# One tile of every sixteenth group of a graph kernel's gathers fetched row by row from two other engines, with the loops unrolled by two turns

### What is the reference?

```python
# layer 0 (GAT, 4 heads of 24), edges extended by one loop per node
h = (x @ W).reshape(N, 4, 24)
e = leaky_relu(a_src[src] + a_dst[dst], 0.2)
e = exp(e - segment_max(e, dst)[dst])
out = segment_sum(e / segment_sum(e, dst)[dst] * h[src], dst)
x = layernorm(x + ln_g * normalize(x + out @ proj_W.T + proj_b) + ln_b)
# layer 1 (8 heads of 12)
K, V, Q = (x @ W + b for each)
E = edge_attr @ We + be
score = exp(clip((K[src] * Q[dst] / sqrt(12) * E).sum(-1), -5, 5))
h = segment_sum(V[src] * score, dst) / (segment_sum(score, dst) + 1e-6)
x = layernorm(x + h)
```

### What does the change do?

Of every sixteenth group (the last of each pair of turns) GpSimd fetches three tiles and not four. The 128 rows of the fourth are fetched by 128 DMAs of one row each: 50 from ScalarE, 5 in each of slots 4 to 13 of the 16, and 78 from SyncE, 7 in each of slots 5 to 14 and 8 in slot 15. Both engines read the row numbers into registers from `idx_row`, which two DMAs fill at the start of each phase. Such a group lies in a place of its own, in the other phase's accumulator tensor, and VectorE waits for the three gathers and for all 128 rows. So that the sixteenth group is known when the code is made, loops are unrolled to two turns a pass. Beside that, SyncE and not TensorE releases the first four buffers of phase 0, an early Exp stands in ScalarE's stream, `ln_b` is read from PSUM, and q's split into three bf16 parts goes straight from PSUM, without ScalarE's fp32 copy of q.

```diff
+FETCH = 2 * RING
+ROWS = 16 * P
+TWO = 16 * (2 * QUAD - 1)
+BY_ACT = {i: (5 * (i - 4), 5 * (i - 4) + 5) for i in range(4, 14)}
+BY_SP = {i: (50 + 7 * (i - 5), 57 + 7 * (i - 5) + (i == 15)) for i in range(5, 16)}
...
-        turn(0, range(first, RING), lambda n: n >= 0, False)
-        turn(1, range(RING), lambda n: True, False)
-        with eng.Fori(LAG, z.NIT - 1) as it:
-            turn(it, range(RING), lambda n: True, True)
-        turn(z.NIT - 1, range(RING + last), lambda n: n < RING, True)
+        turn(0, 0, 0, range(first, RING), lambda n: n >= 0, False)
+        turn(1, 0, 1, range(RING), lambda n: True, False)
+        if z.NPAIR > 2:
+            with eng.Fori(1, z.NPAIR - 1) as m:
+                for odd in range(2):
+                    turn(eng.snap(m * 2 + odd), m, odd, range(RING), lambda n: True, True)
+        turn(z.NIT - 2, z.NPAIR - 1, 0, range(RING), lambda n: True, True)
+        turn(z.NIT - 1, z.NPAIR - 1, 1, range(RING + last), lambda n: n < RING, True)
...
+def fetch_rows(eng, regs, lanes, m, place, table, idx_row, rows_in):
+    a, b = lanes
+    eng.reg_load(regs[0:b - a], idx_row[0:1, bass.ds(m * P + a, b - a)])
+    for n in range(b - a):
+        at = eng.snap(regs[n], min_val=0, max_val=table.shape[0] - 1)
+        eng.dma_start(place[a + n:a + n + 1, QUAD - 1, :], table[bass.ds(at, 1), :]).then_inc(rows_in, 16)
+
+def load_fetched(eng, z, d, idx_row, idx_row_in):
+    head = (z.NPAIR - 1) * FETCH * GE
+    eng.dma_start(idx_row[0:1, 0:(z.NPAIR - 1) * P].rearrange("o (m p) -> o m p", p=P),
+                  d.src[0:head].rearrange("(o m g p j) -> o m g p j", o=1, g=FETCH, p=P, j=QUAD)[:, :, FETCH - 1, :, QUAD - 1],
+                  allow_slow_non_contiguous=True).then_inc(idx_row_in, 16)
+    eng.dma_start(idx_row[0:1, (z.NPAIR - 1) * P:z.NPAIR * P],
+                  d.src[z.E - GE:z.E].rearrange("(o p j) -> o p j", o=1, j=QUAD)[:, :, QUAD - 1],
+                  allow_slow_non_contiguous=True).then_inc(idx_row_in, 16)
...
# gpsimd, both phases (here phase 0)
-                for j in range(QUAD):
-                    pool.indirect_dma_start(got[:, g % RING, j, :], None, d.T0,
+                by_rows = g % FETCH == FETCH - 1
+                to = s.place[0] if by_rows else got[:, g % RING, :, :]
+                for j in range(QUAD - by_rows):
+                    pool.indirect_dma_start(to[:, j, :], None, d.T0,
...
# sync, both phases (here phase 0), at the end of slot()
+            i = RING * odd + k
+            if i in BY_SP:
+                if i == min(BY_SP):
+                    if isinstance(it, int) and it == 0:
+                        sp.wait_ge(s.idx_row_in, 32)
+                        sp.wait_ge(s.t0_stored, 16 * s.t0_parts)
+                    sp.wait_ge(msg_done, p * z.G + m * FETCH + RING)
+                    held(sp, s.nobody)
+                fetch_rows(sp, row_regs, BY_SP[i], m, s.place[0], d.T0, s.idx_row[0], s.rows_in[0])
...
# scalar, phase 0: before the loop, in its first slot, and at the end of slot() (phase 1: the same fetch, no warm)
+        act.wait_ge(s.x_kept, RING)
+        load_fetched(act, z, d, s.idx_row[0], s.idx_row_in)
+            if isinstance(it, int) and it == 0 and k == 0:
+                act.activation(warm[:, :], s.eps[0:1, 0:1], ACT.Exp).then_inc(own_exp, 1)
+                fetch_rows(act, row_regs, BY_ACT[i], m, s.place[0], d.T0, s.idx_row[0], s.rows_in[0])
...
# first buffers of phase 0
+        sp.sem_inc(dst_done, FEED)
-        pe.sem_inc(dst_done, FEED)
...
# vector, both phases (here phase 0)
+                by_rows = odd and k == RING - 1
+                rows = s.got_x[:, k, :, :] if early else s.place[0] if by_rows else got[:, k, :, :]
+                elif k == RING - 1:
+                    dve.wait_ge(gathered[k], p * (z.NPAIR * TWO - 64) + m * TWO + 64 + 48 * odd)
+                    if by_rows:
+                        dve.wait_ge(s.rows_in[0], p * (z.NPAIR * ROWS) + m * ROWS + ROWS)
...
# q's split, phase 0, ScalarE then VectorE
-                act.activation(q_t[:, :, 0, :], ps_q, ACT.Copy, scale=1.0 / float(np.sqrt(D1)))
-                act.activation(q[:, :, :], ps_q, ACT.Copy, scale=1.0 / float(np.sqrt(D1))).then_inc(q_copied, 1)
-                act.wait_ge(q_split, wi * 3 + 3)
+                act.activation(q_t[:, :, 0, :], ps_q, ACT.Copy, scale=1.0 / float(np.sqrt(D1))).then_inc(q_copied, 1)
+                act.wait_ge(q_split, wi * 3 + 4)
-                dve.tensor_tensor(q_t[:, :, 1, :], q[:, :, :], q_t[:, :, 0, :], ALU.subtract).then_inc(q_split, 1)
-                dve.tensor_tensor(q_r[:, :, :], q[:, :, :], q_t[:, :, 0, :], ALU.subtract).then_inc(q_split, 1)
+                for part in (q_t[:, :, 1, :], q_r):
+                    dve.scalar_tensor_tensor(out=part, in0=ps_q, scalar=1.0 / float(np.sqrt(D1)), in1=q_t[:, :, 0, :],
+                                             op0=ALU.mult, op1=ALU.subtract).then_inc(q_split, 1)
```

More of the change, by code:

```diff
@@ L58, in sizes @@
     z.MASKED = z.G * GE - n_edges
+    z.NPAIR = z.NIT // 2
     z.NPASS = -(-n_nodes // WIN) + 1
     z.NPAD = z.NPASS * WIN
-    assert n_nodes % CW == 0 and z.G % RING == 0 and z.MASKED > 0 and z.NIT == z.NW + 1 and z.NIT >= 4
+    assert n_nodes % CW == 0 and z.G % RING == 0 and z.MASKED > 0 and z.NIT == z.NW + 1 and z.NIT >= 4 and z.NIT % 2 == 0
     assert z.NPAD < 1 << 15 and z.G <= 2 * P
@@ L405, in vector @@
         dve.memset(s.attr_t[D:D + 1, :, :], 1.0).then_inc(s.ones_set, 1)
-        dve.memset(s.acc[0][:, :], 0.0).then_inc(s.ones_set, 1)
+        dve.memset(s.acc[0][0:ACC0, :], 0.0).then_inc(s.ones_set, 1)
         dve.memset(s.eps[:, :], EPS).then_inc(s.ones_set, 1)
@@ L616, in turns, with turn @@
         windows = eng.snap(p * z.NW)
-        def turn(it, slots, has, with_node):
+        def turn(it, m, odd, slots, has, with_node):
             at = eng.snap(base + it * RING)
@@ L626, in turn @@
                     own(k, it, at, done)
-                slot(k, it, p, at, rd, lambda c, k=k: has(k + c))
+                slot(k, it, p, at, rd, lambda c, k=k: has(k + c), m, odd)
                 if with_node and k < RING:
                     node(k, it - LAG, at + k, wi)
-        turn(0, range(first, RING), lambda n: n >= 0, False)
-        turn(1, range(RING), lambda n: True, False)
-        with eng.Fori(LAG, z.NIT - 1) as it:
-            turn(it, range(RING), lambda n: True, True)
-        turn(z.NIT - 1, range(RING + last), lambda n: n < RING, True)
+        turn(0, 0, 0, range(first, RING), lambda n: n >= 0, False)
[6 more added lines that the diff above has]
+        turn(z.NIT - 1, z.NPAIR - 1, 1, range(RING + last), lambda n: n < RING, True)
         at = eng.snap(base + z.G)
@@ L703, in edge_phase0 @@
     ps_inv = [ps_t, ps_k[0]]
+    ln_b = ps_c[0:NP, P:P + D]
+    q_r = ps_k[0][0:NP, 2 * D:2 * D + HALF * D].rearrange("q (h e) -> q h e", e=D)
     ps_q = ps_t[0:NP, CW:CW + HALF * D].rearrange("q (h e) -> q h e", e=D)
@@ L714, in edge_phase0 @@
     inv_dev = [sb(f"inv_dev_{n}_", [NP, HALF]) for n in range(2)]
+    warm = sb("warm", [1, 1])
     x1_w = sb("x1_w", [NP, HALF, D])
     kv = sb("kv", [NP, HALF, 2 * D])
-    q = sb("q", [NP, HALF, D])
-    q_r = sb("q_r", [NP, HALF, D])
     q_t = sb("q_t", [NP, HALF, 3, D], BF16)
@@ L764, in sync @@
         regs = [sp.alloc_register(f"row_at0_{k}") for k in range(RING)]
+        row_regs = [sp.alloc_register(f"fetch0_{n}") for n in range(RING)]
         cuts = sorted({0, z.NW // 2, z.NW})
+        sp.sem_inc(dst_done, FEED)
         sp.wait_ge(split_done, 3)
@@ L776, in sync, with slot @@
         sp.wait_ge(d_stored, 16 * (len(cuts) - 1) * len(bands(NP)))
-        def slot(k, it, p, base, rounds, has):
+        def slot(k, it, p, base, rounds, has, m, odd):
             if k == 0:
@@ L790, in scalar, with slot @@
         act.wait_ge(s.rel_copied, 2)
+        act.wait_ge(s.ones_set, 5)
         act.wait_ge(prep, 6)
         act.activation(own_e[:, :, :], own_s[:, :, :], ACT.Exp).then_inc(own_exp, 1)
-        def slot(k, it, p, base, rounds, has):
+        row_regs = [act.alloc_register(f"fetch0a_{n}") for n in range(RING)]
+        act.wait_ge(s.x_kept, RING)
+        load_fetched(act, z, d, s.idx_row[0], s.idx_row_in)
+        def slot(k, it, p, base, rounds, has, m, odd):
+            if isinstance(it, int) and it == 0 and k == 0:
+                act.activation(warm[:, :], s.eps[0:1, 0:1], ACT.Exp).then_inc(own_exp, 1)
             act.wait_ge(score_done, base + (k + PAR + 1))
@@ L799, in slot @@
             act.activation(msg[:, k % PAR, :, D:ACC0], sc_c[:, k % PAR, :, :], ACT.Exp).then_inc(exp_kept, 1)
+            i = RING * odd + k
+            if i in BY_ACT:
+                if i == min(BY_ACT):
+                    if isinstance(it, int) and it == 0:
+                        act.wait_ge(s.idx_row_in, 32)
+                        act.wait_ge(s.t0_stored, 16 * s.t0_parts)
+                    act.wait_ge(msg_done, p * z.G + m * FETCH + RING)
```

(84 more changed lines are left out.)

### What did one profiled run look like?

The page is one execution under the profiler, slowest core; times in us unless marked ns, Lnnn a source line. Parts: engine busy times, 40 slices in busy tenths (PEclk is TensorE's granted clock), DMA queues, the critical chain, the costliest instruction groups (busy, mean ns, idle before and its releaser), DMA issues.

```text
span 2129.9 us, 37316 instructions
## 1 busy us (share of the span) xinstructions
PE 1484.5 (70%) x8315; PEld 1361.6 (64%) x8315; DVE 1413.3 (66%) x4402; ACT 530.8 (25%) x1476; POOL 1576.7 (74%) x1669
## 2 busy tenths in 40 slices
PE   7554444444444444444469999999999999999997
PEld 6554444444444443444468888888888888888887
DVE  5676666666666566566566677776777677676776
ACT  3123222222222223223221222222222222222222
POOL 7677777777777777777567777777777777777775
PEclk8555555555555555555555555555555555555555
DMA  7443333333333333333255555655556555555553
GB/s 168 81 85 75 81 73 75 79 74 75 80 74 75 79 74 73 80 75 73 59 143 150 151 148 150 150 149 151 147 151 151 146 152 151 147 151 151 147 152 93
DMA packets 234066, 241.70 MB, mean 113 GB/s; under 512 B 101087, under 2 KB 206847, under 8 KB 234015
## 3 DMA queue, kind: packets, MB, share of 16 engines
q0 software_dynamic: 66560, 126.07, 25.8%
q1 hardware_dynamic: 154130, 103.22, 19.4%
q10 hardware_dynamic: 13325, 11.89, 1.8%
HBM read 227.04 MB, written 13.96 MB: 113 GB/s over the span
## 4 chain that ended last, share of the span: by engine, by line
POOL 30%; issue 11%; DVE 4%; DMA 3%; PE 2%; POOLq 0%; DVEq 0%; ACT 0%; ACTq 0%
POOL room_t L1138 30%; DMA room_t<-T,idx 3%; DVE got L1272 1%; DVE got L1268 1%; DVE msg L1304 1%; DVE sc_a L1275 1%; PE bank L1227 1%; PE bank L1237 0%; DVE hot L1289 0%; POOLq L1135 0%; PE bank L1213 0%; DVE acc L1300 0%; DVE hot_t L1286 0%; POOLq L1136 0%; DVE y L1334 0%
## 5 line engine op out<-in xcount | busy, mean ns | idle before, releaser
L1138 POOL DMA_INDIRECT room_t<-T,idx x832 | 786.8, 946 | 275.6 <-issue 248.0
L759 POOL DMA_INDIRECT got<-T,idx x800 | 757.7, 947 | 249.8 <-issue 238.6
L873 PE MATMUL bank<-hot,msg 128*100 128x40 f32 x1664 | 323.0, 370 | 479.9 <-DVE msg L997 475.7
L873 PEld LDWEIGHTS bank<-hot,msg 128*100 128x100 f32 x1664 | 293.0, 282 | 496.0 <-DVE msg L997 491.7
L1227 PE MATMUL bank<-w_e,attr_t 97*128 97x96 f32 x1664 | 414.0, 431 | 12.9 <-DVE got L1272 9.7
L1227 PEld LDWEIGHTS bank<-w_e,attr_t 97*128 97x128 f32 x1664 | 375.1, 330 | 30.2 <-issue 29.9
L1237 PE MATMUL bank<-hot,msg 128*104 128x40 f32 x1664 | 326.9, 372 | 37.6 <-DVE msg L1304 33.2
L1237 PEld LDWEIGHTS bank<-hot,msg 128*104 128x104 f32 x1664 | 306.9, 290 | 66.4 <-DVE msg L1304 65.6
L1268 DVE TENSOR_TENSOR got<-room_t,bank 128x384 f32<-128x384 f32 x208 | 114.6, 551 | 226.5 <-DMA room_t<-T,idx 225.8
L1213 PE MATMUL bank<-cst,room_e 128*96 128x128 f32 x832 | 222.0, 423 | 6.3 <-ACTq L1165 4.4
L1171 ACT ACTIVATE bank<-sc_c 128x32 f32<-128x32 f32 x208 | 41.8, 201 | 689.9 <-DVE sc_c L1279 619.9
(11 more groups left out here) (163 smaller groups left out, 1748.4 us busy)
## 6 DMA issues: line engine op xcount, KB each, us to landing
dst_b<-REL SPq DMA_DIRECT2D x416, 120.0 KB
room_e<-in_edge_attr_dram SPq DMA_DIRECT2D x208, 192.0 KB
room_t<-T,idx POOLq DMA_INDIRECT x832
got<-T,idx POOLq DMA_INDIRECT x800
win<-QT SPq DMA_DIRECT2D x208, 22.5 KB
T<-kv ACTq DMA_DIRECT2D x25, 168.0 KB
win<-DT SPq DMA_DIRECT2D x208, 1.9 KB
QT<-q_t ACTq DMA_DIRECT2D x25, 126.0 KB
```

What stands on the lines that cost most here:

```text
L759: pool.indirect_dma_start(got[:, g % RING, j, :], None, d.T0, bass.IndirectOffsetOnAxis(ap=s.idx[:, g, j:j + 1], axis=0)).then_inc(gathere ...
L873: ins = pe.matmul(ps_acc[0:ACC0, 0:WIN], msg[:, n % PAR, j, :], hot[:, n % HOTS, j, :], start=(j == 0), stop=(j == QUAD - 1))
L1138: pool.indirect_dma_start(got[:, g % RING, j, :], None, d.T1, bass.IndirectOffsetOnAxis(ap=s.idx[:, g, j:j + 1], axis=0)).then_inc(gathere ...
```

### How fast was the old version?

| | |
|---|---|
| median of 3 runs | 2131.84 us (2131.09 to 2132.08) |
| the profiled execution | 2131.73 us, span 2129.9 us |
| PE busy | 1484.5 us (70%) |
| VectorE (DVE) busy | 1413.3 us (66%) |
| ScalarE (ACT) busy | 530.8 us (25%) |
| GpSimd (POOL) busy | 1576.7 us (74%) |
| granted TensorE clock | 0.5 of full speed from the second fortieth of the span on |
| mean DMA rate | 113 GB/s |

### What did the forecast say?

The prediction took GpSimd's issue of indirect DMAs to bound both phases: 2131.8 - 33 (spared gathers) + 3 (phase 0 start) + 2 (phase 1 end) - 1 (q split) = 2103 us, range 2092 to 2124.

### Did it help?

Change in run time: +7.8%.

The changed kernel takes 2299.26 us (median of 4 runs, 2290.38 to 2301.99) and the kernel before 2131.47 us: a ratio of 1.078, 95% interval 1.0758 to 1.0804. It is 168 us slower. The span of its profiled execution is 2288.4 us.

The account below looks back on a forecast made before the run.

Parts of the forecast that it names:

- What the spared gathers are worth: GpSimd, both phases: 13 gathers fewer in each, at 1.26 us in phase 0 and 1.28 us in phase 1, save 33 us.
- What a slot with rows costs SyncE: SyncE, both phases: about 0.55 us a DMA, 5.4 us a row slot, 69 us against 79 us for sixteen groups.
- The lead of SyncE: SyncE's row slots: a lag of some 5 us, covered by its lead of three to four groups.
- The rival named: SyncE, phase 1: a row above 0.7 us, say 0.75, gives 84 us over 80; about 2155 us; slower had 0.09.
- The small terms: Net 3 us lost starting phase 0, 2 us lost ending phase 1, about 1 us gained by the shorter q split.
- net 3 us: Start of phase 0: SyncE's row slots slow VectorE's catching up, earlier buffer release helps; net 3 us lost, an estimate.
- The 2 us at the end of phase 1: Phase 1: TensorE, 93% busy, follows the faster gathers only just; 2 us lost at the end.

### Why was the prediction wrong: SyncE's register loads were left out?

**What the spared gathers are worth: right.** The prediction took GpSimd for the binding engine and 26 gathers at 1.26 and 1.28 us for 33 us. With ScalarE's 50 rows alone beside the three gathers the kernel took 2099.3 us, 32 us under the 2130.9 us of before. With all row DMAs, but the registers loaded once in a phase, it took 2102.4 us, where 2103 us had been forecast for the change itself. In phase 1 that kernel was 16.1 us shorter from the first to the last gather (16.6 us forecast). Some 6 us of the gain belong to the other parts of the change: with the fetch taken out altogether the kernel took 2125.0 us.

**What a slot with rows costs SyncE: the step that failed.** The prediction priced a row at the 0.55 us at which SyncE's other DMAs follow each other, had 5.4 us for a slot with seven rows, and 69 us of SyncE's time for sixteen groups, against the 79 us that they take. The row DMAs were cheaper than that, 2.78 us for seven. What the sum left out is the `reg_load` that reads the row numbers, 1.64 us in most slots and 16.3 us in sixteen groups. A slot with rows measured 6.44 us in phase 1, against the 5.0 us in which GpSimd fetches a group, and SyncE's work in sixteen groups (the time they take less SyncE's waits) was some 84.5 us and not 69.

This is the main cause of the whole outcome. With the same DMAs and the registers loaded once, SyncE's slot fell to 4.67 us and the kernel from 2299.3 to 2102.4 us: without the loads it is 197 us faster. With SyncE's 78 rows alone the kernel took 2293.7 us (one run), with ScalarE's alone 2099.3 us, so it is SyncE's loads that count and not ScalarE's, although ScalarE's took 1.29 us each in the median. With loads widened to whole fours, which SyncE made in 0.69 or 0.91 us and with which every row was fetched as in the change, the kernel took 2132.9 us.

**How a slow SyncE slows the rest.** SyncE also loads the destination indices, the table window and, in phase 1, the edge attributes of every group. VectorE waited 417 us for table windows, so its messages came late, and GpSimd, which may refill a buffer only after them, waited 194 us for messages where it had waited 16 us. SyncE's own waits for a free buffer fell from 1337 us to 144 us. So the work taken off the binding engine made another one binding.

**The lead of SyncE: the second step that failed.** The prediction let the lag in the slots with rows, put at 5 us, be covered by a lead of three to four groups. The lag is 11 x (6.44 - 5.0) = 16 us in sixteen groups of phase 1. The traces show two losses:

- In phase 1 the mean itself was too high. SyncE's work of 84.5 us in sixteen groups exceeds the 78.7 us in which they pass with the registers loaded once, and it waited 3.9 us on top, so they took 88.4 us.
- In phase 0 the mean would have fitted: some 75 us of work, against 78.7 us with the registers loaded once. Still sixteen groups took 82.7 us, with 7.6 us in which SyncE waited for a free buffer. It may load only four groups ahead, so it stood still before the eleven slots with rows, and in them it fell behind by more than this lead.

No run gave SyncE a longer lead, so what the limit costs is read from these waits and not from an experiment.

**The rival named.** The prediction's strongest way to slower was SyncE setting the pace in phase 1 once a row costs over 0.7 us: at 0.75 us it had 84 us for sixteen groups, and 2155 us in all. The engine, the way and nearly the price were right: SyncE's work in sixteen groups of phase 1 rose from 29 to 84.5 us, which is 0.71 us for each of the 78 rows. The time was far off. The rival's own terms (13 x 4 us lost in phase 1, with phase 0 and the small terms as forecast) give some 2170 us and not 2155. Phase 0, held to be safe, lost 39 us up to its last gather. Phase 1 lost 70 us from the first to the last gather and not 52. Another 50 us came behind the last gathers of the two phases (20 us between them, 30 us at the end), because VectorE's messages trailed the gathers: for the last group of phase 1 they came 35 us after its last gather started, and 5 us after it before the change.

**The small terms.** With the registers loaded once, the time up to the last gather of phase 0 fell by 13.4 us, which is the 16.4 us of the spared gathers less the 3 us that the prediction took back at the start of the phase. That net 3 us hides two larger parts, which the prediction didn't size: with the fetch taken out, this stretch was 7 us shorter than before the change, and the 16.4 us of spared gathers brought only 6 us beyond that, so the fetch still cost some 10 us there. That the net came out at 3 us is partly luck. In the changed kernel GpSimd's first long wait for messages grew from 6.3 to 17.2 us; it was 11.7 us with the registers loaded once, and with the fetch taken out no wait for messages passed 0.3 us. The 2 us at the end of phase 1 were not seen (15.3 us from the last gather to the end, against 15.0), and no run separated q's split.

**Other causes, set aside.** Doubled loop bodies fetch more code (instruction packets 38 before, 146 without the fetch of rows, 324 in the change), but the kernel with them and without the fetch was 6 us faster than before, and the one with registers loaded once fetched 314 packets and took 2102.4 us. The row DMAs do not disturb the other transfers enough to be seen: all 128 were there in the run of 2102.4 us. In that run each engine fetched its same few rows over and over, so whether scattered rows cost a little more was not separated. The kernel with wide loads fetched the right ones, and its 30 us more go with SyncE's cycle in phase 1: 81.8 us for sixteen groups, against 78.7 us. This lag hid behind GpSimd, which can gather eight groups ahead, and 20 us of it came out behind the last gather (35.7 us from there to the end, against 15.3 us).

### What carries over to other kernels?

Price an engine's added work from its whole instruction stream, with the register loads and address steps between the DMAs; the profile doesn't count them as busy, so an engine without busy time can be full. Look at that engine's own waits before and after: here they fell from 1337 to 144 us. Where an engine feeds others with a bounded lead, first compare its work with the pace over a whole cycle, then slot by slot: lag beyond the lead is lost even where the mean fits, as in phase 0 here. Where another engine can run ahead through a ring of buffers, its pace hides the lag until the ring is used up or the phase ends, so follow the distance between producer and consumer through the phase. On the two engines that issue DMAs here, read values into registers in whole fours from a start that is a multiple of four, even if some go unused.

### What did the runs show of the hardware that was not expected?

The time of a register load from SBUF depended here on where it starts and on whole fours, not on the count alone. On SyncE, 7 numbers off a multiple of four took 1.64 us, 7 numbers from a multiple of four 1.11 us, 8 from a multiple of four 0.69 us, and 12 from one 0.91 us. On ScalarE, 5 numbers off a multiple of four took 1.30 us and from one 0.72 us. Reading 8 was faster than reading 7. That a load is made of reads of four where start and count allow it, and of single ones elsewhere, would fit these numbers; no run here looked inside one. The Trainium skill, DMA: Bandwidth & Descriptors, Latency and other measured facts, gives a `tensor_load` a floor of about 600 ns, and says that the compiler unrolls by four to spread that cost. SyncE's loads of 8 numbers, 0.69 us in the median, agree with such a floor; the shortest load of the changed kernel, 0.54 us on SyncE, lies a little under it.

A DMA of one row was issued by SyncE in 0.23 us, and one came every 0.42 us with its address steps; the loads of 120 partitions took 0.33 us to issue.

In the kernels with two turns in a loop body VectorE stands still at places that the profile puts down to no other engine. The waits of the kernel without the fetch of rows:

```profile
DVE sc_a L1033 <- issue: 39.6, 10, 4.4
DVE got L1364 <- issue: 23.0, 18, 3.7
```

In the kernel before these two lines had 0.4 us and 0.2 us. VectorE was not the binding engine, and the kernel with these waits was 6 us faster than the one before. The Trainium skill, Runtime: NRT & Kernel Launch, Instruction fetch mechanics, says that a taken branch to code outside the window held by an engine makes it wait for the code to be fetched; the ten waits of up to 4.4 us and the growth from 38 to 146 instruction packets agree with that, but no run separated them from anything else.
